# Places of half one computed ahead of the last lookups of half two, with scatters of attention terms between its key loads

## The diff under test

The places of half one (`px`, `miss`, `place`) are computed after lookup five's selection and ahead of those of lookups six and seven. To that end the comparisons of half one all follow the selection of lookup four; before, each stood ahead of one selection of half two. GpSimd issues the 92 scatters in three parts: 16 ahead of the key loads of lookup six, 16 ahead of those of lookup seven, and 60 behind. PHASES follows, with a gap of four slots left out. No arithmetic changes.

```diff
         PHASES += pick(range(4)) + [("v", 4)]
-        for k in range(4, 8):
-            PHASES += POST + pick((k,))
-        PHASES += [("l", 1), ("gap", 4), ("l", 12), ("s", 1), ("l", 8), ("v", 1)]
+        PHASES += POST + pick((4,)) + 3 * POST + [("l", 1)] + pick((5,)) + [("l", 10)] + pick((6, 7))
+        PHASES += [("l", 2), ("s", 1), ("l", 8), ("v", 1)]
         PHASES += [("gap", 32)] + 4 * POST + [("l", 1), ("gap", (LAST - FIRST) * STEPS), ("v", 1)]
...
-            for k in range(8):
+
+            for k in range(6):
                 windows(k)
             pool.wait_ge(s_place, 1)
             pool.wait_ge(s_zst, ZEROED)
-            for b in range(NB):
+            for b in range(16):
+                start_of(b)
+            windows(6)
+            for b in range(16, 32):
+                start_of(b)
+            windows(7)
+            for b in range(32, NB):
                 start_of(b)
...
-                for k in range(4):
+
+                yield from post(0)
+                yield from pick(4)
+                for k in range(1, 4):
                     yield from post(k)
-                    yield from pick(k + 4)
                 me.last()
                 did(dve.memset(hi[:, :, :], 0.0))
                 me.last()
                 dve.tensor_scalar(px[:, 0, :], lo[:, 0, :], 1.0, None, ALU.mult).then_inc(s_lo, 1)
                 yield
 
+                yield from pick(5)
                 dve.wait_ge(s_lo, 1)
                 dve.wait_ge(s_hi, 32)
                 did(dve.tensor_scalar(px[:, 1, :], hi[:, 0, :], -1.0, None, ALU.add))
...
                 dve.tensor_tensor(out=place[:, :, :], in0=px[:, :, :],
                                   in1=miss[:, :].unsqueeze(1).to_broadcast([P, 2, NB]), op=ALU.add).then_inc(s_place, 1)
                 yield
+
+                for k in (6, 7):
+                    yield from pick(k)
```

## The program it belongs to

```python
h = conv(x)                                   # 16 x 735 x 64
h = h + recurrent_layers(layernorm(h))        # two layers, one tanh step per time
x_flat = layernorm(h).reshape(M, 64)          # M = 16*735 nodes
hh = (x_flat @ W_gat).reshape(M, 4, 4)
a_src, a_dst = (hh * att_src).sum(-1), (hh * att_dst).sum(-1)
src, dst = edge_index + self loops            # 262144 edges, then M loops
e = leaky_relu(a_src[src] + a_dst[dst], 0.2)
ee = exp(e - segment_max(e, dst)[dst])
alpha = ee / (segment_sum(ee, dst)[dst] + 1e-16)
agg = segment_sum(hh[src] * alpha, dst) + b_gat
# layernorm of agg, top 2 of 4 experts, softmax of the two, gelu experts
```

## The kernel as it stood

| what | value |
|---|---|
| time, median of 3 runs | 2747.66 us (2745.8 to 2753.72) |
| profiled execution: own time, span | 2756.61 us, 2754.9 us |
| busy share PE, DVE, ACT, POOL | 64%, 53%, 32%, 68% |
| costliest group | L696 POOL, gathers of table rows: 938 of them, 907.1 us busy |
| chain that ended last, by engine | PE 32%, POOL 28%, DVE 16%, issue 14%, DMA 8% |
| chain that ended last, largest line | POOL gathered L696, 21% |

### One profiled run, no edit

One profiled execution on the slowest core, in us unless ns is written; L12 is line 12 of the kernel. 1 busy time (PEld: TensorE's weight loads), 2 busy tenths in 40 slices (PEclk: granted clock), 3 DMA queues, 4 the chain that ended last, 5 costly groups with the idle time before them and its releaser, 6 DMA issues.

```text
span 2754.9 us, 31884 instructions
## 1 busy us (share of the span) xinstructions
PE 1766.2 (64%) x8140; PEld 1307.2 (47%) x8140; DVE 1469.5 (53%) x4217; ACT 886.0 (32%) x2782; POOL 1862.4 (68%) x1845
## 2 busy tenths in 40 slices
PE   2799999999999999647777767777767000000000
PEld 2577777777777777335544545544545000000000
DVE  7899777688756555623333333333333333333378
ACT  0244555455544444123233233233233000000054
POOL 3877555575257567777777777777777777777672
PEclk9899999899999998755555555555555555555555
DMA  5450000000100000011111111111111111111422
GB/s 144 205 242 1 2 2 2 2 2 1 34 11 13 10 12 12 9 24 30 31 35 29 31 34 30 31 35 29 31 33 31 23 20 18 20 20 18 160 64 36
DMA packets 123361, 104.54 MB, mean 38 GB/s; under 512 B 72868, under 2 KB 111871, under 8 KB 118015
## 3 DMA queue, kind: packets, MB, share of 16 engines
q1 hardware_dynamic: 69919, 72.80, 8.1%
q0 software_dynamic: 46288, 16.47, 6.9%
q10 hardware_dynamic: 7056, 14.02, 1.4%
HBM read 41.52 MB, written 61.57 MB: 37 GB/s over the span
## 4 chain that ended last, share of the span: by engine, by line
PE 32%; POOL 28%; DVE 16%; issue 14%; DMA 8%; ACT 1%; POOLq 0%; DVEq 0%; ACTq 0%; SPq 0%
POOL gathered L696 21%; PE bank L1667 9%; DMA gathered<-node_rows,ix_st 8%; PE bank L1754 5%; PE bank L1740 3%; PE bank L1721 3%; POOL ends L706 3%; PE bank L1655 2%; DVE keys_a L919 2%; DVE keys_b L919 2%; POOL gathered L692 2%; PE bank L1699 1%; PE bank L1614 1%; PE bank L1680 1%; DVE add L1398 1%
## 5 line engine op out<-in xcount | busy, mean ns | idle before, releaser
L696 POOL DMA_INDIRECT gathered<-node_rows,ix_st x938 | 907.1, 967 | 300.5 <-issue 273.4
L741 ACT ACTIVATE ring<-bank,cols 128x16 f32<-128x16 f32 x1472 | 366.2, 274 | 515.5 <-PE bank L1667 495.2
L1667 PEld LDWEIGHTS bank<-ring,params 128*128 128x128 f32 x2940 | 433.2, 195 | 107.1 <-ACT ring L741 65.2
L1379 DVE TENSOR_TENSOR sc_e<-gathered,fil 128x32 f32<-128x32 f32 x134 | 28.8, 215 | 796.4 <-DMA gathered<-node_rows,ix_st 796.4
L1667 PE MATMUL bank<-ring,params 128*128 128x16 f32 x2940 | 420.2, 254 | 0.0
L1844 PE MATMUL bank<-XT,params 128*128 x368 | 217.5, 695 | 172.9 <-ACT area L816 172.9
L662 POOL DMA_INDIRECT area<-keys,line x184 | 188.1, 1022 | 137.3 <-DVE line L1026 83.3
L1858 PE MATMUL bank<-ident,lane_mg 128*128 128x128 f32 x8 | 2.1, 441 | 428.4 <-DVE lane_mg L1422 428.4
L1849 PE MATMUL bank<-params,area 128*128 128x64 f32 x736 | 253.2, 448 | 29.5 <-ACT area L816 29.5
L628 POOL TENSOR_TENSOR ring<-ring 128x256 f32<-128x256 f32 x93 | 97.5, 1049 | 246.2 <-DVE ring L1290 241.3
L1851 PE MATMUL bank<-params,ones 1*128 1x64 f32 x736 | 252.2, 444 | 0.0
(11 more groups left out here) (387 smaller groups left out, 3471.2 us busy)
## 6 DMA issues: line engine op xcount, KB each, us to landing
states<-lane_src SPq DMA_DIRECT2D x24, 1024.0 KB, 25.5
gathered<-node_rows,ix_st POOLq DMA_INDIRECT x1072, 2.4
states<-dump SPq DMA_DIRECT2D x136, 96.0 KB, 2.0
experts_out<-area ACTq DMA_DIRECT2D x47, 256.0 KB
XT<-experts_out SPq DMA_DIRECT2D x3, 2944.0 KB, 10.2
starts<-lane_src SPq DMA_DIRECT2D x4, 1024.0 KB, 7.1
area<-keys,line POOLq DMA_INDIRECT x184, 2.4
area<-experts_out SPq DMA_DIRECT2D x1, 2944.0 KB, 23.9
```

The costliest lines, as they stand in the source:

```text
L696: pool.indirect_dma_start(G[:, k, u, :], None, table, bass.IndirectOffsetOnAxis(ap=ix_st[:, k, u:u + 1], axis=0))\
L741: act.activation(hs[l][:, c % 3, j * B:(j + 1) * B], bank[STEP_BANK[l][c % 2]][:, j * B:(j + 1) * B], ACT.Tanh, bias=cols[:, B_B + l:B_B + ...
L1667: mm(bank[STEP_BANK[l][c % 2]][:, j * B:(j + 1) * B], aw[:, l, :], before_, start=False, stop=True, skip_group_check=True)\
```

## A guess before measuring

GpSimd's descriptor work was taken as the bound: 971 + 210.7 = 1181.7 us against 1180.66, or +14 - 13 = +1 us, with the gather loop unchanged. The forecast was 2749 us, range 2741 to 2757 us.

## Timing with the edit

The changed kernel takes 2737.41 us (median of 20 runs, 2729.93 to 2749.11), the kernel before, timed beside it, 2751.03 us (20 runs, 2742.99 to 2758.86). (The two medians are 13.6 us apart, but single executions of one kernel spread over 16 to 19 us, so the ratio is the better measure.) The profiled execution after took 2748.02 us, with a span of 2746.3 us, 8.6 us less than the span before.

A forecast was written before the change was run, and what follows sets the result against it.

The forecast's parts named there:

- What bounds the kernel where the change acts: From lookup five's key loads to the last scatter, GpSimd's descriptor work sets the time: 210.7 us without its idle time.
- under the key loads: Half one's places are ready some 10 us behind lookup five's line numbers, during GpSimd's key loads, and cause no wait.
- +14 us for a later lookup five: Three groups of half-one comparisons ahead of lookup five put its key loads at 971 instead of 956.98 us.
- -13 us of idle time filled: 32 early scatters fill GpSimd's idle time before the key loads of lookups six and seven, 5.76 and 7.83 us.
- The prediction's own way to a faster kernel: Lookup five slips less than dealt, gaining up to 13 us, 2735 us; chance of faster 0.12.
- The earlier end of the pipeline: Before the gathers: they wait for GpSimd until 1180.66 us, not for the table, stored at 1165.50 us.
- The gather loop, which sets the rest, keeps its length: Behind the scatters, the loop of gathers was taken as unchanged in length, adding nothing to the forecast.

## Review

### Why the prediction was wrong

The main cause of the 0.4% is a collision in the gather loop, 1.4 ms long, behind the place that was changed. The loop works in halves of a round, 8 gathers by GpSimd each, while VectorE works on the half before. VectorE's scan over 180 elements holds up the fourth of the 8 gathers when it starts a little ahead of it. In the profiled executions the fourth gather was long in 101 of 134 halves before and in 58 after, and the loop went from 1382.8 to 1373.7 us: 9.1 us, where the ratio of the times stands for some 11 us. An unused instruction on VectorE that moves the scan by a fraction of a microsecond gave the kernel before the same time (2737.21 us, ratio 0.9955) as the change did (2737.41 us, ratio 0.996).

- *What bounds the kernel where the change acts: right.* GpSimd was named, with its work from lookup five's key loads to the last scatter. After the change it runs without a wait from 969.22 us to 1179.07 us, 209.85 us, where 210.7 us was forecast. The places came at 979.46 us, under the key loads, as was said.
- *The two terms ahead of the gathers, +14 us for a later lookup five and -13 us of idle time filled: right in kind, the first a little large.* Lookup five came 12.2 us later. The difference is -1.6 us between the two profiles, about -1 us counted from the start of the lookups, where +1 us was forecast. The prediction's own way to a faster kernel, 2735 us if lookup five slips less than dealt, is thus not what happened: the measured 2737.41 us lies near it by chance. When GpSimd's scatters were put back behind all key loads, with the rest of the change left in, they ended 11.6 us later, counted from the first key load. So the split of the scatters is worth about what the earlier comparisons cost, and no more.
- *The earlier end of the pipeline (1151.60 instead of 1161.85 us) gains nothing: right.* It had been said that the gathers wait for GpSimd. In the profile of the kernel before with three unused VectorE instructions added ahead of the gather loop the last rows came at 1148.90 us, and the gathers still began at 1178.97 us, behind GpSimd's scatters; its loop took 1383.2 us. In that profile and in the changed kernel's TensorE's mean granted clock between 1000 and 1100 us was 1.00, against 0.88 in the profile before, so the earlier end goes with the clock and is not shown to be the change's.
- *"The gather loop, which sets the rest, keeps its length": wrong, and this step failed.* It lost 9.1 us, where the part ahead of it gained 1.6 us. The prediction took the loop as fixed without looking at how its gathers were spread. The loop's instructions are the same in both kernels; its timing is not. It runs on GpSimd's gathers back to back, so a lengthening of gathers counts in full (the fourth gathers together took 9.1 us less, and so did the loop), and a scan that starts 0.05 to 0.26 us ahead of the fourth gather lengthens it, to an end some 1.28 us behind the scan's start. In the changed kernel VectorE's burst on the second half starts 0.1 us later (1.65 against 1.54 us behind the half's last gather), the scan falls beside the gather's start, and the gather goes first.
- *That the collision is the gain, as far as these runs can tell, is shown from both sides.* With the scans moved by one small instruction in both kernels, the kernel before takes 2737.21 us and the changed one 2738.17 us. With the second half's scan alone moved in the kernel before, 38 of the 41 long gathers beside that scan are gone, and it takes 2741.92 us, a ratio of 0.9961.
- *The gain does not belong to what the change does.* The changed kernel with three unused instructions ahead of the loop, at a place where VectorE waits, has 98 long fourth gathers again, a loop of 1381.7 us, and a ratio to before of 0.9994 (0.9979 to 1.0009). With GpSimd's old order, but VectorE's and TensorE's new one, the short loop stayed (1375.1 us).

What stays open is why VectorE's burst in the second half starts 0.1 us later in the changed kernel. It did so in one other, the changed kernel with GpSimd's old order (1.63 us), and these two have the same instructions on VectorE in the same order; the two changed kernels with VectorE instructions added, in the loop or ahead of it, were back at 1.54 us. The order of GpSimd's scatters is not the cause. Where the code lies in memory may be one, but that is argued, not shown, and each build was traced once.

The Trainium skill, page "SBUF — State Buffer", section "Who interferes with whom", says that a VectorE instruction with two SBUF inputs contends with a GpSimd instruction that reads SBUF, and that the order of issue decides which of the two waits. The trace agrees on the order: with the scan 0.13 us ahead the gather takes 1.15 us, and with the scan 0.04 us ahead the gather keeps its 0.94 us and the scan takes 0.60 instead of 0.53 us. The page's "🎯 Summary: rules for kernel authors" has the loser wait until the other instruction is finished. For this pair the measurement says less: the scan loses 0.07 us beside a gather of 0.94 us, and a gather that loses ends 1.28 us behind the scan's start, not the 0.53 + 0.94 = 1.47 us of a wait for the whole scan. What the two instructions share was not tested.

### What to carry to other kernels

When a long loop runs back to back on one engine, look at how its instructions' times are spread before forecasting that a change ahead of it leaves it alone: here the fourth of eight gathers was long in 101 of 134 halves, and over the eight profiles the loop lasted from 1366.0 to 1383.2 us, by where the scan started. A gain of half a per cent in a kernel with such a loop is not the change's until the loop's length has been compared, and a few idle instructions ahead of the loop are a cheap test of whether it stays. Here one small instruction on the engine that has time to spare was worth as much as the rearrangement.

### What the runs showed of the hardware that was not expected

- The collision has a sharp edge. A scan that starts about 0.05 us or more ahead of the gather keeps its 0.53 us and lengthens the gather (to 1.24 us at the edge). One that is less ahead leaves the gather at 0.94 us and is itself lengthened, to 0.60 us at the edge. One that starts 0.05 us behind the gather costs neither anything (0.53 and 0.94 us).
- Executions differ by up to 10 us long before the gathers: lookup zero's key loads came between 758.70 and 769.17 us in the eight profiles, in kernels that are the same up to there. A difference of 1.6 us between two profiles says little until it is counted from a common point.
- TensorE's granted clock fell at different times. Between 900 and 1000 us it was 1.00 (2.4 GHz) in all eight profiles, with TensorE busy throughout. Between 1000 and 1100 us its mean, of stretches at 2.4 and at 1.2 GHz, was 1.00 in the profile of the changed kernel, 0.88 before, and 0.69 in the kernel before with both scans later. There the last rows came at 1171.75 us, the last scatters waited 3.49 us for rows, and the first gather waited for the table (1175.46 us): in such an execution the end of the pipeline does set where the gathers begin.
